# The own rows' K/V projection of unit u+2 ahead of the transposes of unit u's mix, in the first three units

## The chip, the cores and the metric

The kernel runs on the 8 NeuronCores of one Trainium2 chip. Each core takes 128 rows of one of the four sequences: an even core the first half of a sequence, an odd core the second half, with the first half as the rows before it. All cores run one program on their own data, and no core waits for another. The metric is the device time of the slowest core in microseconds (us).

## The reference

The layer is a macaron block in float32: half a linear layer with a low-rank addition (the "ffn"), a mixed attention, and the ffn once more. Cut to what matters:

```python
x = x + 0.5 * ffn(layernorm(x))     # ffn: ((x @ W.T) + (x @ A.T) @ B.T) / norm_of_columns * magnitude
q, k, v = h @ Wq, h @ Wk, h @ Wv    # h = layernorm(x); 32 heads of q, 8 of k and v, 128 wide
o_lin = gla_scan(softmax(q), softmax(k), v, log_sigmoid(k) / 16)   # S = S * exp(g) + k v^T; o = q S
y = sliding_window_attn(rope(q), rope(k), v)                       # window of 64, blocks of 64
x = x + bfloat16(0.5 * y + 0.5 * o_lin) @ Wo
x = x + 0.5 * ffn(layernorm(x))
```

Shapes: x is 4 x 256 x 512; four query heads share one head of k and v.

## The kernel before, in words

The kernel writes the instruction stream of each engine by hand; the engines meet through semaphores. TensorE computes all products and transposes, VectorE (DVE) the rotations, masks, mixes and the scan over the gates, ScalarE (ACT) exponentials, logarithms and copies out of PSUM, GpSimd (POOL) the additions and scalings in SBUF, and SyncE (SP) issues nearly all transfers.

A start-up of about 25 us computes the first ffn. Then a loop runs over 8 **units**; one unit is one K/V head with its four query heads. The output product of a unit runs three units later (`LAG = 3`), so that in units 0, 1 and 2 TensorE has no output products to do; from unit 3 on they stand between the other steps.

What a unit `u` does on TensorE, in the order of its stream (line numbers of the profile, which are those of the helper that records the instruction):

- the K/V projection of unit u+1 for the core's **own** rows (`project_kv(u + 1, (OWN,))`, L324), in all units but the first and the last; for unit 1 it stands ahead of the loop
- the transposes of the rotated k (L367, L368) and q (L374) of unit u, behind waits for `k_roped`, `summed` and `q_roped`
- the K/V projection of unit u+1 for the rows before, **past** (L324)
- the scores of the window (L392), which wait for the copies `qrT` (by ScalarE, L629) and `krT` (by VectorE, L814)
- transposes of the softmaxes of q and k (L399, L405), the first half of q's projection of unit u+2 (L309)
- the scores of the linear part (L426), a transpose (L431), the second half of the q projection (L309)
- the transposes of the next unit's k for its gates (L336), the state's product (L441)
- the four transposes of `mix` (L449): VectorE makes `mix`, the sum of both kinds of scores (L894), in four pieces, each with a count of the semaphore `mixed`
- the products with the state (L459), which wait for `state_copied` from ScalarE (L665), and those with the values (L463), which wait for `m_copied`: VectorE copies the transposed mix to `mT` (`copy_m`, L820)

The projections of one K/V head write one PSUM bank, `kv_bank`, own and past rows in a half each. `project_kv` therefore waits for `k_rotated` and `vmix_made` of the unit before, VectorE's last reads of that bank (`prepare_k`, L776 to L786). VectorE's stream around the mix is: `prepare_k(u+1)`, mix (L894), the maximum of the next q (L754) and its first product (L765), `copy_m` (L820), `erec_k` (L800), the scan `G` (L808, it sets `summed`), the second product of q (L768), in units 1 to 4 a product on `effT` (L834), and the copy `krT` (L814). ScalarE's stream there is: state copies (L664, L665), the gate's exponential and logarithm (L583, L585), `open_gates` (L596 to L603, behind `summed`), the copy of the last output `o_bf` (L612), and `qrT` (L629).

The weights come from HBM by SyncE's queue, in order of its stream: per unit 512 KB of `wkv_raw`, 1024 KB of `wq_raw` and 1024 KB of `wo_raw`, each with two buffers. A load waits until the buffer's last reader is done: `wkv` for `kv_made`, which counts finished past projections, `wq` for `q_made`, `wo` for `wo_lo_made`.

Of the kernel before, what the change touches and what calls it, by code (L numbers as in the profile page):

```python
# [12 lines left out]
P = 128  # L13
B, N, HID = 4, 256, 512
H, KVH, D, W = 32, 8, 128, 64
# [4 lines left out]
KT = HID // P  # L20
# [16 lines left out]
PAST, OWN = 0, 1  # L37
# [25 lines left out]
UNITS = KVH  # L63
HEAD_HALVES = (slice(0, GRP // 2), slice(GRP // 2, GRP))
QBUF = 2
LAG = 3
OBUF = LAG + 1
WARM_UP = 13
# [2 lines left out]
def layer_program(nc, xs, wq, wkv, wo, fwT, lora, mag, consts, out):  # L71
    ctx = ExitStack()
    with ctx:
        def sb(name, shape, dt=F32):
            return ctx.enter_context(nc.sbuf_tensor(name, shape, dt))
# [4 lines left out]
        def sems(name, n=2):  # L80
            return [sem(f"{name}{i}") for i in range(n)]
# [12 lines left out]
        xT = sb("xT", [P, KT, HALVES, P])  # L94
# [2 lines left out]
        rstd = sb("rstd", [P, HALVES])  # L97

        wq_raw = [sb(f"wq_raw{i}", [P, KT, QW]) for i in range(QBUF)]
        wkv_raw = [sb(f"wkv_raw{i}", [P, KT, 2 * D]) for i in range(2)]  # L100
        wo_raw = [sb(f"wo_raw{i}", [P, GRP, HID]) for i in range(2)]
        wo_hi = [sb(f"wo_hi{i}", [P, GRP, HID], F32R) for i in range(OBUF)]
        wo_lo = [sb(f"wo_lo{i}", [P, GRP, HID], F32R) for i in range(OBUF)]
# [47 lines left out]
        kv_made_in = kv_bank[:, :].rearrange("p (t c d) -> p t c d", t=HALVES, c=2)  # L151
# [6 lines left out]
        lora_bank = (state_bank, score_bank, lin_bank, out_bank)  # L158
        sum_bank = state_bank

        x_in, wq_in, wkv_in, wo_in = sems("x_in"), sems("wq_in", QBUF), sems("wkv_in"), sems("wo_in")
        wo_hi_made, wo_lo_made = sem("wo_hi_made"), sem("wo_lo_made")
        ident_in, tables_in, lora_in, mag_in, fw_in = (
            sem("ident_in"), sem("tables_in"), sem("lora_in"), sem("mag_in"), sems("fw_in", KT))
# [12 lines left out]
        q_made, kv_made, kv_copied = sem("q_made"), sem("kv_made"), sem("kv_copied")  # L177
# [22 lines left out]
        @block.sync  # L200
        def _(sp):
            sp.dma_start(x[:, OWN, :], xs[OWN]).then_inc(x_in[OWN], 16)
            for k in range(KT):
                sp.dma_start(effT[:, k, :], fwT[k * P:(k + 1) * P, :]).then_inc(fw_in[k], 16)
            sp.dma_start(half_mag, mag.to_broadcast([P, HID])).then_inc(mag_in, 16)

            def load_wkv(g):
                if g >= 2:

                    sp.wait_ge(kv_made, g - 1)  # L210
                sp.dma_start(wkv_raw[g % 2][:, :, :], wkv[g]).then_inc(wkv_in[g % 2], 16)

            def load_wq(g):

                if g >= QBUF:
                    sp.wait_ge(q_made, g - QBUF + 1)
                sp.dma_start(wq_raw[g % QBUF][:, :, :], wq[g]).then_inc(wq_in[g % QBUF], 16)

            def load_wo(g):
                if g >= 2:  # L220
                    sp.wait_ge(wo_lo_made, (g - 1) * GRP)
                sp.dma_start(wo_raw[g % 2][:, :, :], wo[g]).then_inc(wo_in[g % 2], 16)

            load_wkv(0)
            load_wq(0)
            sp.dma_start(cst[:, C_COS:], consts[:, C_COS:]).then_inc(tables_in, 16)
            load_wkv(1)
            load_wq(1)
            load_wo(0)
            for g in range(KVH):  # L230
                if g + 2 < KVH:
                    load_wkv(g + 2)
                    load_wq(g + 2)
                if g + 1 < KVH:
                    load_wo(g + 1)
            for half in range(2):
                sp.wait_ge(out_copied, half + 1)
                cols = slice(half * HID // 2, (half + 1) * HID // 2)
                sp.dma_start(out[:, cols], out_sb[:, cols]).then_inc(stored, 16)
            sp.wait_ge(stored, 32)  # L240

        @block.tensor
        def _(pe):
# [69 lines left out]
            def project_kv(u, tiles=(OWN, PAST)):  # L313
                if u == 0:
                    pe.wait_ge(ffn_added, 2)
                else:
                    pe.wait_ge(k_rotated, u)
                    pe.wait_ge(vmix_made, u)
                pe.wait_ge(wkv_in[u % 2], 16 * (u // 2 + 1))
                for t in tiles:  # L320
                    if u == 0:
                        pe.wait_ge(xT_made[1], tile_count(1, t))
                    for k in range(KT):
                        mm = pe.matmul(kv_made_in[:, t, :, :], xT[:, k, t, :], wkv_raw[u % 2][:, k, :],  # L324
                                       start=k == 0, stop=k == KT - 1)
                if tiles[-1] == PAST:
                    mm.then_inc(kv_made, 1)
# [32 lines left out]
            for u in range(UNITS):  # L360
                last = u == UNITS - 1

                if 0 < u and not last:
                    project_kv(u + 1, (OWN,))
                pe.wait_ge(k_roped, u + 1)
                pe.wait_ge(summed, u + 1)
# [6 lines left out]
                for h in range(GRP):  # L373
                    i = pe.transpose(turn_bank[:, h * P:(h + 1) * P], rc_q[u % 2][:, h, :], ident)  # L374
# [14 lines left out]
                for n in range(NB):  # L389
                    for hp in range(2):  # L390
                        r = n * 2 + hp
                        mm = pe.matmul(score_bank[:, r * P:(r + 1) * P],  # L392
                                       qrT[:, n, 2 * hp:2 * hp + 2, :].rearrange("p h t -> p (h t)"),
                                       krT[:, WIN_KEYS[n], :], start=True, stop=True)
# [49 lines left out]
                elif LAG <= u and u + 2 < UNITS:  # L444
                    output(u - LAG, range(1, GRP - 1))

                for r in range(ROWS):
                    pe.wait_ge(mixed, u * ROWS + r + 1)
                    i = pe.transpose(turn_bank[:, r * P:(r + 1) * P], mix[:, r, :], ident)  # L449
# [607 lines left out]
```

## Time and profile before

| what | value |
|---|---|
| time, median of 3 runs | 158.12 us (157.97 to 158.84) |
| the profiled execution's own time | 158.39 us |
| its span, slowest core (core 0) | 156.6 us; all cores 155.6 to 156.6 |
| granted TensorE clock, all cores | 0.998 to 1.000 of full speed |
| TensorE (PE) busy | 149.4 us, 95% of the span |
| weight loads (PEld) | 109.9 us, 70%, beside the matmuls |
| VectorE busy | 101.5 us, 65% |
| ScalarE busy | 99.0 us, 63% |
| GpSimd busy | 80.7 us, 52% |
| transfers | 23.96 MB, mean 153 GB/s |
| chain that ended last | PE 75%, DMA 12%, DVE 4%, ACT 4% |

The profile is one execution on the slowest core, times in us from the span's start. The loop begins at about 36 us and a unit takes about 14 us. Matmuls are pipelined: a group's time as shown runs to the end of its last matmul, and the next group starts before that, so what a group costs TensorE is read from start to start. `PE` rows are matmuls and transposes, `PEld` rows the loads of the stationary operand, which run beside them. A float32 matmul shows as several: the eight of L324 are one projection of 128 rows.

### The profile page before, as it was taken

The page shows a single profiled execution, that of the slowest core. Times are in us where ns is not written, and L with a number is a line of the kernel's source. Part 1 is how long each engine was busy: PE and PEld are TensorE (multiplying, and loading weights), DVE is VectorE, ACT ScalarE, POOL GpSimd, SP SyncE. Part 2 cuts the span into 40 slices and gives each one's busy share as a digit, 9 for nine tenths or more (in the row PEclk, how much of TensorE's full clock was granted, in tenths as well). Part 3 has the DMA queues.
Part 4 walks back from the last instruction along what each step waited for, and adds up shares of the span by engine and source line. Part 5 has one row for each costly group of instructions (what it writes and reads, how often), then busy time and mean ns, then how long its engine had stood idle before and what let it go on. Part 6 is the DMA issues. An engine that isn't in the chain of part 4 may idle for free.

```text
span 156.6 us, 2594 instructions; the slowest of 8 cores (155.6 to 156.6 us)
## 1 busy us (share of the span) xinstructions
PE 149.4 (95%) x724; PEld 109.9 (70%) x724; DVE 101.5 (65%) x321; ACT 99.0 (63%) x344; POOL 80.7 (52%) x82
## 2 busy tenths in 40 slices
PE   7999898999999999999999999999999999999992
PEld 7843344759657955866796788688778987776881
DVE  2458872447798299559919972994599587257551
ACT  3153422557977885896788759767967797763130
POOL 3003300352777467866746794668666667576100
PEclk9999999999999999999999999999999999999999
DMA  4889992089990995399179628943600620000001
GB/s 147 192 270 383 328 327 80 0 209 251 316 295 8 276 224 174 80 270 274 50 220 225 231 33 265 231 144 96 176 0 0 182 90 0 0 0 2 4 0 67
DMA packets 5102, 23.96 MB, mean 153 GB/s; under 512 B 576, under 2 KB 960, under 8 KB 3040
## 3 DMA queue, kind: packets, MB, share of 16 engines
q1 hardware_dynamic: 4752, 23.33, 50.7%
q10 hardware_dynamic: 336, 0.46, 1.2%
q8 instruction: 6, 0.10, 0.3%
q14 instruction: 8, 0.07, 0.1%
HBM read 23.53 MB, written 0.26 MB: 152 GB/s over the span
## 4 chain that ended last, share of the span: by engine, by line
PE 75%; DMA 12%; DVE 4%; ACT 4%; issue 1%; SPq 1%; DVEq 0%
PE bank L324 15%; PE bank L309 14%; DMA wq_raw<-wq_dram 6%; DMA effT<-fwT_dram 6%; PE bank L463 5%; PE bank L426 5%; PE bank L345 4%; PE bank L347 4%; PE bank L392 4%; PE bank L459 3%; PE bank L259 3%; PE bank L486 2%; PE bank L449 2%; PE bank L374 2%; PE bank L399 2%
## 5 line engine op out<-in xcount | busy, mean ns | idle before, releaser
L958 POOL TENSOR_TENSOR wo_lo<-wo_raw,wo_hi 128x512 fp32r<-128x512 f32 x32 | 40.5, 1278 | 14.7 <-ACT wo_hi L509 14.5
L309 PE MATMUL bank<-wq_raw,xT 128*128 128x512 f32 x64 | 30.4, 597 | 0.5 <-DMA wq_raw<-wq_dram 0.3
L324 PE MATMUL bank<-wkv_raw,xT 128*128 128x256 f32 x128 | 30.1, 379 | 0.0
L324 PEld LDWEIGHTS bank<-wkv_raw,xT 128*128 128x128 f32 x128 | 23.8, 190 | 3.8 <-issue 1.0
L850 DVE CUSTOM_DVE_ANT_0 sc<-bank,cst 128x128 f32<-128x128 f32 x32 | 7.5, 288 | 20.6 <-PE bank L392 20.6
L509 ACT ACTIVATE wo_hi<-wo_raw 128x512 fp32r<-128x512 f32 x32 | 20.2, 638 | 0.0
L936 POOL TENSOR_TENSOR rc_q<-rc_q,rs_q 128x512 f32<-128x512 f32 x8 | 12.9, 1608 | 14.0 <-DVE rs_q L768 14.0
L309 PEld LDWEIGHTS bank<-wq_raw,xT 128*128 128x128 f32 x64 | 10.9, 190 | 9.4 <-issue 8.7
L345 PE MATMUL bank<-wo_hi,o_r 128*128 128x512 f32 x32 | 15.2, 475 | 0.0
L645 ACT ACTIVATE sc<-sc,scmin 128x128 f32<-128x128 f32 x32 | 12.5, 393 | 2.3 <-DVE scmin L850 2.3
L557 ACT ACTIVATE es_q<-bank,nmax_q 128x128 f32<-128x128 f32 x32 | 11.3, 370 | 3.5 <-DVE rs_q L768 3.5
L347 PE MATMUL bank<-wo_lo,o_r 128*128 128x512 f32 x32 | 12.6, 395 | 0.0
L941 POOL TENSOR_TENSOR rc_k<-rc_k,rs_k 128x256 f32<-128x256 f32 x8 | 5.8, 729 | 12.3 <-DVE rs_k L786 12.3
L426 PEld LDWEIGHTS bank<-kg,qg 128*128 128x128 f32 x64 | 8.1, 191 | 3.0 <-DVE kg L871 2.7
L894 DVE SCALAR_TENSOR_TENSOR mix<-sc,srec,bank 128x128 f32<-128x128 f32 x32 | 9.0, 342 | 1.6 <-DVE bank L884 1.5
L459 PE MATMUL bank<-qg,state 128*128 128x256 f32 x32 | 8.5, 388 | 0.8 <-ACT state L665 0.8
L392 PEld LDWEIGHTS bank<-krT,qrT 128*128 128x128 f32 x64 | 8.4, 192 | 0.8 <-ACT qrT L629 0.2
L426 PE MATMUL bank<-kg,qg 128*128 128x64 f32 (+1 forms) x64 | 8.8, 280 | 0.2 <-DVE kg L871 0.2
L577 ACT ACTIVATE lnk<-bank 128x256 f32<-128x256 f32 x8 | 3.1, 384 | 9.0 <-PE bank L336 9.0
L273 PE MATMUL bank<-ones 128*128 128x128 f32 x40 | 7.7, 365 | 1.0 <-POOL ones L925 1.0
L952 POOL TENSOR_TENSOR es_k<-es_k,erec_k 128x256 f32<-128x256 f32 x8 | 4.9, 614 | 6.9 <-DVE erec_k L800 6.8
L392 PE MATMUL bank<-krT,qrT 128*128 128x128 f32 x64 | 8.4, 275 | 0.0
(121 smaller groups left out, 322.0 us busy)
## 6 DMA issues: line engine op xcount, KB each, us to landing
wq_raw<-wq_dram SPq DMA_DIRECT2D x8, 1024.0 KB, 9.2
wo_raw<-wo_dram SPq DMA_DIRECT2D x8, 1024.0 KB, 6.1
wkv_raw<-wkv_dram SPq DMA_DIRECT2D x8, 512.0 KB, 6.3
effT<-fwT_dram SPq DMA_DIRECT2D x4, 256.0 KB, 7.1
cst<-consts_dram SPq DMA_DIRECT2D x1, 512.0 KB, 12.9
x<-xs_dram SPq DMA_DIRECT2D x1, 256.0 KB, 3.3
x<-xs_dram ACTq DMA_DIRECT2D x1, 256.0 KB, 7.4
mT<-mag_dram SPq DMA_DIRECT2D x1, 256.0 KB, 9.0
```

The costliest lines, as they stand in the source:

```text
L309: mm = pe.matmul(q_bank[:, :], xT[:, k, OWN, :], wq_raw[u % QBUF][:, k, :], start=first, stop=last)
L324: mm = pe.matmul(kv_made_in[:, t, :, :], xT[:, k, t, :], wkv_raw[u % 2][:, k, :], start=k == 0, stop=k == KT - 1)
L345: pe.matmul(out_bank[:, :], o_r[u % OBUF][:, h, :], wo_hi[u % OBUF][:, h, :], start=False, stop=False, skip_group_check=True)
L347: mm = pe.matmul(out_bank[:, :], o_r[u % OBUF][:, h, :], wo_lo[u % OBUF][:, h, :], start=False, stop=u == UNITS - 1 and h == GRP - 1, skip ...
L392: mm = pe.matmul(score_bank[:, r * P:(r + 1) * P], qrT[:, n, 2 * hp:2 * hp + 2, :].rearrange("p h t -> p (h t)"), krT[:, WIN_KEYS[n], :], ...
L426: mm = pe.matmul(lin_bank[:, r * P:r * P + LIN_COLS[n]], qg[:, n, 2 * hp:2 * hp + 2, :].rearrange("p h t -> p (h t)"), kg[:, LIN_KEYS[n]], ...
L459: pe.matmul(parts[n], state[:, n, :], qg[:, n, :, :], start=n == 0, stop=False, skip_group_check=True)
L509: act.activation(wo_hi[g % OBUF][:, h, :], wo_raw[g % 2][:, h, :], ACT.Copy).then_inc(wo_hi_made, 1)
L557: a = act.activation(es_q[u % 2][:, h, :], q_bank[:, h * D:(h + 1) * D], ACT.Exp, bias=nmax_q[u % 2][:, h:h + 1], accum_out=esum_q[u % 2][ ...
L645: a = act.activation(sc[:, r, :], sc[:, r, :], ACT.Exp, scale=-1.0, bias=scmin[:, r:r + 1], accum_out=ssum[:, r:r + 1])
L936: pool.tensor_tensor(rc_q[i][:, :, :], rc_q[i][:, :, :], rs_q[i][:, :, :], ALU.add).then_inc(q_roped, 1)
L958: pool.tensor_tensor(wo_lo[g % OBUF][:, h, :], wo_raw[g % 2][:, h, :], wo_hi[g % OBUF][:, h, :].bitcast(F32), ALU.subtract).then_inc(wo_lo ...
```

## The change

Three things are changed. In units 0, 1 and 2 TensorE issues `project_kv(u + 2, (OWN,))` right ahead of the transposes of `mix`; in units 1, 2 and 3 the projection of unit u+1's own rows no longer stands at the head. Units 4, 5 and 6 keep it at the head, and the one for unit 1 stays ahead of the loop. `wkv_raw` has three buffers instead of two (`KVBUF = 3`), since unit u+2's weights are now read while unit u+1's past rows still have to be projected. And SyncE issues the third `wkv` load ahead of its loop, without a wait; in the loop it loads three units ahead.

```diff
@@ TensorE, the loop
-                if 0 < u and not last:
+                if LAG < u and not last:
                     project_kv(u + 1, (OWN,))
                 pe.wait_ge(k_roped, u + 1)
                 pe.wait_ge(summed, u + 1)
...
                 elif LAG <= u and u + 2 < UNITS:
                     output(u - LAG, range(1, GRP - 1))
 
+                if u < LAG:
+                    project_kv(u + 2, (OWN,))
                 for r in range(ROWS):
                     pe.wait_ge(mixed, u * ROWS + r + 1)
@@ TensorE, project_kv
-                pe.wait_ge(wkv_in[u % 2], 16 * (u // 2 + 1))
+                pe.wait_ge(wkv_in[u % KVBUF], 16 * (u // KVBUF + 1))
@@ SyncE
             def load_wkv(g):
-                if g >= 2:
-                    sp.wait_ge(kv_made, g - 1)
-                sp.dma_start(wkv_raw[g % 2][:, :, :], wkv[g]).then_inc(wkv_in[g % 2], 16)
+                if g >= KVBUF:
+                    sp.wait_ge(kv_made, g - KVBUF + 1)
+                sp.dma_start(wkv_raw[g % KVBUF][:, :, :], wkv[g]).then_inc(wkv_in[g % KVBUF], 16)
...
             load_wo(0)
+            load_wkv(2)
             for g in range(KVH):
+                if g + KVBUF < KVH:
+                    load_wkv(g + KVBUF)
                 if g + 2 < KVH:
-                    load_wkv(g + 2)
                     load_wq(g + 2)
```

TensorE's stream from the end of unit 1 to the scores of unit 2, before. `bank1` is `kv_bank`, `bank2` holds the transposes of q and of the mix, `bank6` the output; the number behind a name is its buffer.

```order
L441 MATMUL bank4<-kv1,k2 128x128
L449 MATMUL bank2<-cst,mix 128x128 x4
L459 MATMUL bank6<-qg,state 128x256 x2
L463 MATMUL bank6<-mT,vmix1 128x256
L463 MATMUL bank6<-mT,kv1 128x256
L324 MATMUL bank1<-wkv_raw1,xT 128x256 x4
L367 MATMUL bank3<-cst,rc_k0 128x128
L368 MATMUL bank3<-cst,rc_k0 128x128
L374 MATMUL bank2<-cst,rc_q0 128x128 x4
L324 MATMUL bank1<-wkv_raw1,xT 128x256 x4
L392 MATMUL bank5<-krT,qrT 128x128 x4
```

The same place now; its line numbers are those of the changed kernel (L444 was L441, L454 was L449, L327 was L324).

```order
L444 MATMUL bank4<-kv1,k2 128x128
L327 MATMUL bank1<-wkv_raw0,xT 128x256 x4
L454 MATMUL bank2<-cst,mix 128x128 x4
L464 MATMUL bank6<-qg,state 128x256 x2
L468 MATMUL bank6<-mT,vmix1 128x256
L468 MATMUL bank6<-mT,kv1 128x256
L370 MATMUL bank3<-cst,rc_k0 128x128
L371 MATMUL bank3<-cst,rc_k0 128x128
L377 MATMUL bank2<-cst,rc_q0 128x128 x4
L327 MATMUL bank1<-wkv_raw0,xT 128x256 x4
L395 MATMUL bank5<-krT,qrT 128x128 x4
```

The first row of L324 has gone from behind L463 to ahead of the transposes of `mix`; the weights it reads are those of unit 3 in buffer 0 of three. Nothing else changed places on TensorE, and the streams of VectorE, ScalarE and GpSimd are the same as before.

SyncE's stream from the second `wkv` load on, before:

```order
L211 DMA wkv_raw1<-wkv_dram 128x1024
L217 DMA wq_raw1<-wq_dram 128x2048
L222 DMA wo_raw0<-wo_dram 128x2048
L211 DMA wkv_raw0<-wkv_dram 128x1024 [waits kv_made]
L217 DMA wq_raw0<-wq_dram 128x2048 [waits q_made]
L222 DMA wo_raw1<-wo_dram 128x2048
```

And now:

```order
L212 DMA wkv_raw1<-wkv_dram 128x1024
L218 DMA wq_raw1<-wq_dram 128x2048
L223 DMA wo_raw0<-wo_dram 128x2048
L212 DMA wkv_raw2<-wkv_dram 128x1024
L212 DMA wkv_raw0<-wkv_dram 128x1024 [waits kv_made]
L218 DMA wq_raw0<-wq_dram 128x2048 [waits q_made]
L223 DMA wo_raw1<-wo_dram 128x2048
```

One `wkv` load stands behind the first `wo` load without a wait; the load that waits for `kv_made` is that of unit 3 instead of unit 2.

## Rows read from the trace of the kernel before

**Rows 1.** Waits of TensorE's matmuls (PE) and weight loads (PEld), 40 to 81 us: who waited, for whom, sum, times, longest

```profile
PE bank L459 <- ACT state L665: 0.8, 3, 0.3
PE bank L309 <- DMA wq_raw<-wq_dram: 0.3, 1, 0.3
...
PEld bank L463 <- DVE mT L820: 1.4, 3, 0.5
```

**Rows 2.** TensorE's timeline, unit 1 to 2: start, length, line, operation, idle before

```profile
59.49 0.89 PE L449 MATMUL bank<-cst,mix 128*128 128x128 f32 x4
60.63 1.13 PE L459 MATMUL bank<-qg,state 128*128 128x256 f32 x4 [0.24 <-ACT state L665]
61.85 0.70 PE L463 MATMUL bank<-mT,vmix 128*128 128x256 f32 x2
...
62.82 1.89 PE L324 MATMUL bank<-wkv_raw,xT 128*128 128x256 f32 x8
...
64.77 0.60 PE L374 MATMUL bank<-cst,rc_q 128*128 128x128 f32 x4
65.20 1.89 PE L324 MATMUL bank<-wkv_raw,xT 128*128 128x256 f32 x8
66.93 1.05 PE L392 MATMUL bank<-krT,qrT 128*128 128x128 f32 x8
...
68.48 1.88 PE L309 MATMUL bank<-wq_raw,xT 128*128 128x512 f32 x4
```

**Rows 3.** The same of unit 3, where output products stand in between

```profile
89.68 1.03 PE L459 MATMUL bank<-qg,state 128*128 128x256 f32 x4
90.55 0.59 PE L463 MATMUL bank<-mT,vmix 128*128 128x256 f32 x2
...
91.41 1.89 PE L324 MATMUL bank<-wkv_raw,xT 128*128 128x256 f32 x8
```

**Rows 4.** VectorE's timeline, end of unit 1

```profile
58.88 1.12 DVE L894 SCALAR_TENSOR_TENSOR mix<-sc,srec,bank 128x128 f32<-128x128 f32 x4 [0.21 <-DVE bank L884]
...
60.52 0.68 DVE L765 TENSOR_TENSOR rc_q<-bank,cst 128x512 f32<-128x512 f32 x1
61.12 0.68 DVE L820 COPY mT<-bank 128x512 f32<-128x512 f32 x1
61.72 0.16 DVE L800 RECIPROCAL erec_k<-esum_k 128x2 f32<-128x2 f32 x1
61.93 0.69 DVE L808 TENSOR_TENSOR_SCAN G<-bank,lnk 128x256 f32<-128x256 f32 x1
...
63.19 1.16 DVE L834 TENSOR_TENSOR effT<-effT,colscale 128x512 f32<-128x512 f32 x1
64.97 0.36 DVE L814 COPY krT<-bank 128x192 f32<-128x192 f32 x1 [0.62 <-PE bank L368]
```

**Rows 5.** ScalarE's timeline, unit 1 and the head of unit 2

```profile
55.08 0.40 ACT L645 ACTIVATE sc<-sc,scmin 128x128 f32<-128x128 f32 x1 [0.18 <-DVE scmin L850]
...
59.47 0.38 ACT L577 ACTIVATE lnk<-bank 128x256 f32<-128x256 f32 x1 [1.14 <-PE bank L336]
...
62.66 0.20 ACT L596 ACTIVATE mids<-G 128x2 f32<-128x2 f32 x1 [0.81 <-DVE G L808]
...
64.12 0.57 ACT L612 ACTIVATE o_bf<-bank 128x512 bf16<-128x512 f32 x1
65.40 0.60 ACT L629 ACTIVATE qrT<-bank 128x512 f32<-128x512 f32 x1 [0.71 <-PE bank L374]
...
67.18 0.22 ACT L557 ACTIVATION_READ_ACCUMULATOR es_q<-bank,nmax_q 128x1 f32 x1
```

**Rows 6.** Two stretches (busy times by engine, clock, DMA share, GB/s); the page's transfer issues

```profile
27.40:31.00 3.60, 3.36 (x16) 2.68 (x15) 1.65 (x4) 1.85 (x9) 1.27 (x1) 1.00 0.00 0
31.00:40.50 9.50, 9.31 (x46) 6.64 (x45) 5.37 (x17) 6.48 (x26) 3.62 (x5) 1.00 0.85 235
...
wq_raw<-wq_dram SPq DMA_DIRECT2D x8, 1024.0 KB, 9.2
```

More of the change, by code:

```diff
@@ L65 @@
 QBUF = 2
+KVBUF = 3
 LAG = 3
@@ L99, in layer_program @@
         wq_raw = [sb(f"wq_raw{i}", [P, KT, QW]) for i in range(QBUF)]
-        wkv_raw = [sb(f"wkv_raw{i}", [P, KT, 2 * D]) for i in range(2)]
+        wkv_raw = [sb(f"wkv_raw{i}", [P, KT, 2 * D]) for i in range(KVBUF)]
         wo_raw = [sb(f"wo_raw{i}", [P, GRP, HID]) for i in range(2)]
@@ L159, in layer_program @@
         sum_bank = state_bank
-        x_in, wq_in, wkv_in, wo_in = sems("x_in"), sems("wq_in", QBUF), sems("wkv_in"), sems("wo_in")
+        x_in, wq_in, wkv_in, wo_in = sems("x_in"), sems("wq_in", QBUF), sems("wkv_in", KVBUF), sems("wo_in")
         wo_hi_made, wo_lo_made = sem("wo_hi_made"), sem("wo_lo_made")
@@ L323, in project_kv @@
                     for k in range(KT):
-                        mm = pe.matmul(kv_made_in[:, t, :, :], xT[:, k, t, :], wkv_raw[u % 2][:, k, :],
+                        mm = pe.matmul(kv_made_in[:, t, :, :], xT[:, k, t, :], wkv_raw[u % KVBUF][:, k, :],
                                        start=k == 0, stop=k == KT - 1)
```

## The prediction

> **What bounds the kernel now.** I read the two lists of waits of TensorE first [rows 1], then its instructions in the order of time in one unit that waits [rows 2] and in one that doesn't [rows 3], and last those of VectorE and ScalarE beside them [rows 4, 5]. In the window from 40 to 81 us, which holds the first three units of the loop, TensorE's matmuls waited three times for the state (0.8 us in sum, longest 0.3) and once for a transfer of `wq_raw` (0.3 us), and the weight load of the last group three times for the copied mix `mT` (1.4 us) [rows 1]. Elsewhere in the unit its instructions follow each other to a tenth. So TensorE is the bound, and what it idles at these places is paid in full at the end.
>
> The size of the idling comes from the spacing of starts. In unit 1 the four transposes of `mix` (L449) start at 59.49 and the next group (L459) at 60.63: 1.14 us. Four transposes that wait for nothing take 65.20 - 64.77 = 0.43 [rows 2]. So 0.71 is lost: the last `mix` is made at 58.88 + 1.12 = 60.00 [rows 4], so the transposes wait for it, and L459 then waits 0.24 more for the state. From L459 to the K/V projection it takes 62.82 - 60.63 = 2.19, in unit 3 without a wait 91.41 - 89.68 = 1.73 [rows 2, 3]. So 0.46 more is lost, to `copy_m`, which ends at 61.12 + 0.68 = 61.80, 0.05 ahead of L463 at 61.85. That copy is late by VectorE's own queue: the product at 60.52 ends at 61.20, when the transposes have long been done [rows 4]. **Lost in this unit: 1.17 us.** Both waits stand three times in [rows 1], once in each of units 0, 1 and 2; at most 3 x 1.17 = 3.5 us is there to be had. In unit 3 a part of the output product stands at this place and the waits are gone.
>
> **What the change moves.** Eight matmuls (two rows of four in the order; 62.82 + 1.73 = 64.55, by the spacing 66.93 - 65.20 of the same eight forms) go from the head of units 1, 2 and 3 to the place ahead of the `mix` transposes of units 0, 1 and 2. No matmul is added or taken away. Two terms follow: the wait ahead is covered, and the cover at the head is gone.
>
> I follow unit 1 in the times of before [rows 2, 4, 5]:
> - 59.49: the projection starts at once. What it waits for, `k_rotated` and `vmix_made` of unit 2, is made by VectorE ahead of the first `mix` at 58.88. It ends at 59.49 + 1.73 = 61.22.
> - 61.22: the transposes; `mix` was ready at 60.00. L459 at 61.22 + 0.43 = 61.65; the state, for which it waited until 60.63, is ready. Its two waits cost nothing now.
> - The last transpose ends at 61.22 + 0.60 = 61.82. VectorE is free since 61.20, so `copy_m` runs from about 61.86 (a semaphore takes 0.04 or 0.05: 61.80 to 61.85 above, and 62.62 to 62.66 between `G` and `mids`) to 62.54. L463 could start at 61.65 + 0.87 (90.55 - 89.68, [rows 3]) = 62.52 and starts at about 62.59. Each such wait also shows the first weight load: L459 lasts 1.13 behind its wait and 1.03 in unit 3, so 0.10. The two L463 groups are done at 62.59 + 0.10 + 0.86 (91.41 - 90.55) = 63.55.
> - 63.55: the head of unit 2, now without a projection. Its first transpose needs `summed`. `erec_k` starts 0.60 behind the start of `copy_m` (61.72 - 61.12), at 62.46, lasts 0.16; the scan `G` follows at about 62.62, 0.69 later than in before, and ends at 63.31. That is 0.2 us early: no wait, but this margin was 64.55 - 62.62 = 1.9 us before.
> - Six transposes take 65.20 - 64.55 = 0.65 (64.55 is the end of the projection, above); the projection of the past rows starts at 64.20 (before: 65.20) and ends at 65.93. **By TensorE alone the scores (L392) start 66.93 - 65.93 = 1.0 us sooner.**
> - What is late next is ScalarE. Behind `G` it makes the gates and copies the last output: from `mids` at 62.66 to the end of `o_bf` at 64.12 + 0.57 = 64.69, then it waits 0.71 for TensorE before it copies `qrT` [rows 5]. All of this moves back by 0.69: `o_bf` ends at 65.38, `qrT` runs from 65.38 to 65.98, and the scores start at about 66.02, with 0.1 for the weight load that is bare behind a wait. The gain is 66.93 - 66.12 = 0.81. Back to back ScalarE starts up to 0.1 before the earlier instruction's end, so 0.81 to 0.9.
> - The other input of the scores, `krT`, stands on VectorE behind the product `effT`: 63.19 + 0.69 + 1.16 = 65.04, then the copy: 0.36, so 65.40. It is hidden by 0.5 us.
>
> **Does ScalarE's delay grow from unit to unit?** It now ends `qrT` 0.05 before the scores where it had 66.93 - 66.00 = 0.93. It has 0.18 of idle time ahead of its exponentials and 1.14 ahead of L577 in each unit [rows 5], together more than the 0.9 by which it is late, so each unit starts afresh. In between, `project_q` (L309, 68.48) stands 1.55 behind the scores and needs the exponentials of q, which end at 67.18 + 0.22 = 67.40, 2.00 behind the start of `qrT`. Behind the change it starts at least 0.60 + 0.05 + 1.55 = 2.20 behind that start: 0.2 us of margin, no wait.
>
> **Transfers.** `wkv` of unit 2 is issued with the first loads instead of behind a wait for `kv_made`; the row of SyncE behind it then loads unit 3's in its place, with the same wait and the same 512 KB ahead of the `wq` transfer for which TensorE waited 0.3 us [rows 1, 6]. From 27.40 to 31.00 no byte moves in before [rows 6], so the early transfer has its own time and is landed long before 45 us. All later `wkv` loads keep their wait, and SyncE's last `wkv` leaves earlier, with nothing behind it that would be late. I price the transfers at nothing; from both sides: if the 0.3 us went, 0.3 faster; if the early 512 KB lay in the way of the start-up's loads, 0.52 MB at the 235 GB/s of the stretch from 31.0 to 40.5, 2.2 slower. I take nothing, since its issue stands behind all of them on SyncE, and the wait for `kv_made` is the next thing there, so no issue is held up either.
>
> **The sum.** Three boundaries of 0.81 to 0.9 are 2.4 to 2.7; I take 2.5 us, as the two short waits will not all be paid in full. The terms come from one execution of 158.39 us (span 156.6 and 1.8 around it), which becomes 155.9; the median of before is 158.12, 0.27 less, so the forecast is 158.12 - 2.5 = **155.6 us**. Its own range: 3 x 1.0 with the 0.3 of the transfer gives 154.8; at 0.6 a boundary, 156.3.
>
> **A rule of the skill against the change.** VectorE's product `effT`, with both inputs in SBUF, takes 1.16 us where `copy_m` and the product `rc_q` from PSUM take 0.68 [rows 4]. The Trainium skill (GPSIMD Engine Reference, section Specifications) says that GpSimd's SBUF interfaces are shared with VectorE, with contention where a VectorE instruction has two SBUF inputs. By that rule only `effT` among these can slow further when the change puts it beside other work of GpSimd, and its 0.5 us of cover would have to go first; the sum stays. It speaks against the last rival below, whose price would need the copy and the scan to slow too.
>
> **The rivals.**
> - *ScalarE takes the place of the wait.* The chain from the end of the `mix` transposes over `copy_m`, `G`, the gates and `o_bf` to `qrT` comes out 0.3 to 0.5 longer than by single rows, or `project_q` waits too as its margin of 0.2 is gone. For: the chain is as long as TensorE's own work, to 0.1 us. Against: every link is a measured duration. Each boundary then gives 0.3 to 0.6: 157.2 to 156.3, about 156.8.
> - *No change.* TensorE comes sooner and waits for transfers: `wq` takes 9.2 us in the middle [rows 6], and later units may lack the slack that 2.5 us takes from them. Against: only one transfer is waited for in [rows 1], and the `wq` loads move with `q_made`, hence with TensorE. A wait of 2.5 us would give 158.1. Here also belongs that the projection doesn't fill the gap.
> - *Slower.* Place: VectorE between the `mix` transposes and `krT`. If the shifted instructions all slow beside GpSimd as `effT` does against `rc_q` (1.16 / 0.68 = 1.7), `copy_m` and `G` cost 0.95 more, `rs_q` (from the end of `G` at 62.62 to 63.19, 0.57) 0.40 and `effT` as much again as it is over 0.68, 0.48: `krT` ends at 65.40 + 1.83 = 67.2 instead of under 65.9, and the scores start at 67.3, 0.4 later than before. Three times: 158.1 + 1.2 = 159.3. It decides from where `krT` ends 1.5, or `qrT` 0.8, later than I reckon. Against: `copy_m` and `G` stand in the rows at 0.68 and 0.69 with GpSimd at work.
>
> **How the numbers follow.** Forecast 0.66, ScalarE's wait 0.16, no change 0.10, slower 0.08. What a measurement here can tell from no change is 0.5%, 0.8 us: the first two are faster by more (0.82), the third within (0.10), the last slower (0.08). The range from 154.7 to 157.1 takes the forecast's own range, a tenth more below it, and the larger part of the first rival.
>
> **What would show it.** In the changed trace the eight matmuls at the end of units 0, 1, 2 start right behind L441's successor, the `mix` transposes behind them take 0.43 to the next group, and no wait for the state is left; `copy_m` waits for TensorE by 0.6, `G` starts 1.4 behind the transposes' start; ScalarE's 0.71 ahead of `qrT` is gone and TensorE's scores wait by 0 to 0.2. From score to score units 0-1, 1-2 and 2-3 are shorter by 0.8 to 0.9 each, and everything from unit 4 on keeps its spacing. I am wrong if the head's first transpose waits for `summed`, if `qrT` ends much behind 66.0 in the times above, or if the first 40 us change.

## The result, and the profile after

| | before | after |
|---|---|---|
| first measurement, median | 158.44 us (4 runs) | 156.38 us (156.14 to 157.12, 4 runs) |
| ratio to before, 95% interval | | 0.9876 [0.9835, 0.9917] |
| the same kernel in two later groups | 158.16, 158.04 us | 155.44, 155.41 us; ratio 0.9819 [0.9798, 0.984] and 0.9831 [0.9807, 0.9854] |
| span of the profiled execution, slowest core | 156.6 us | 154.5 us |
| spans of its cores | 155.6 to 156.6 | 151.8 to 154.5, six of eight at 153.1 to 153.4 |
| TensorE busy | 149.4 us, 95% | 147.8 us, 96% |

(The 158.44 us are the three runs of the table above, with their median of 158.12, and a fourth of 158.77.)

The change makes the kernel 2.1 us faster in its first measurement and 2.6 to 2.7 us faster in the two later ones. (Where a die ran at a lower clock, the run is left out of the ratios.)

What answers to [rows 2] in the changed kernel: TensorE's timeline of the slowest core (core 7), start, length, line, operation. L454 was L449, L464 was L459, L468 was L463, L395 was L392.

```profile
59.45 1.89 PE L327 MATMUL bank<-wkv_raw,xT 128*128 128x256 f32 x8
61.18 0.60 PE L454 MATMUL bank<-cst,mix 128*128 128x128 f32 x4
61.62 1.03 PE L464 MATMUL bank<-qg,state 128*128 128x256 f32 x4
62.57 0.70 PE L468 MATMUL bank<-mT,vmix 128*128 128x256 f32 x2
63.10 0.59 PE L468 MATMUL bank<-mT,kv 128*128 128x256 f32 x2
63.53 0.27 PE L370 MATMUL bank<-cst,rc_k 128*128 128x128 f32 x1
...
64.19 1.89 PE L327 MATMUL bank<-wkv_raw,xT 128*128 128x256 f32 x8
65.92 1.05 PE L395 MATMUL bank<-krT,qrT 128*128 128x128 f32 x8
```

The transposes of the mix take 0.44 to the next group (1.14 before), and no idle time stands in front of L464. What is left is 62.57 - 61.62 = 0.95 where 0.87 do, and a first group of 0.70 instead of 0.59: L468 still waits a little for the copy `mT`.

VectorE beside it, which answers to [rows 4]:

```profile
61.82 0.69 DVE L825 COPY mT<-bank 128x512 f32<-128x512 f32 x1 [0.66 <-PE bank L454]
62.43 0.15 DVE L805 RECIPROCAL erec_k<-esum_k 128x2 f32<-128x2 f32 x1
62.50 0.67 DVE L813 TENSOR_TENSOR_SCAN G<-bank,lnk 128x256 f32<-128x256 f32 x1
...
63.73 1.32 DVE L839 TENSOR_TENSOR effT<-effT,colscale 128x512 f32<-128x512 f32 x1
64.97 0.34 DVE L819 COPY krT<-bank 128x192 f32<-128x192 f32 x1
```

And ScalarE, which answers to [rows 5]:

```profile
63.20 0.20 ACT L601 ACTIVATE mids<-G 128x2 f32<-128x2 f32 x1 [1.40 <-DVE G L813]
...
64.67 0.57 ACT L617 ACTIVATE o_bf<-bank 128x512 bf16<-128x512 f32 x1
65.14 0.58 ACT L634 ACTIVATE qrT<-bank 128x512 f32<-128x512 f32 x1
```

`copy_m` now waits for TensorE, the scan starts 0.07 behind `erec_k`, and ScalarE goes from `o_bf` to `qrT` without the 0.71 of idle time. `qrT` ends at 65.72 and `krT` at 65.31; the scores start at 65.92 and wait for neither.

The list of TensorE's waits from 25 to 85 us, which answers to [rows 1]: the state is gone from it, the transfer has grown.

```profile
PE bank L312 <- DMA wq_raw<-wq_dram: 0.8, 1, 0.8
...
PEld bank L468 <- DVE mT L825: 1.0, 3, 0.3
```

I read the start of the first q product (which tells how late the start-up was) and the starts of the scores of units 0 to 3 on every core. These are the numbers the rest goes by:

| core | first q product | scores, unit 0 to 1 | 1 to 2 | 2 to 3 | scores of unit 3 to the end | wait for wq in unit 0 |
|---|---|---|---|---|---|---|
| before, core 0 (slowest) | 22.21 | 14.31 | 14.02 | 14.02 | 75.60 | 0.25 |
| before, core 2 | 21.99 | 14.43 | 14.03 | 14.02 | 75.50 | 0.70 |
| before, core 4 | 21.33 | 14.30 | 14.02 | 14.02 | 75.60 | none |
| after, core 0 | 21.89 | 13.39 | 13.04 | 13.04 | 75.69 | none |
| after, core 4 | 20.47 | 13.39 | 13.04 | 13.05 | 75.46 | none |
| after, core 7 (slowest) | 22.61 | 13.89 | 13.04 | 13.04 | 75.50 | 0.76 |

The three units give 0.91 + 0.98 + 0.98 = 2.87 us on a core that doesn't wait for a transfer. The slowest core of this execution lost 0.50 of it in unit 0, where the wq transfer came late (13.89 instead of 13.39), and its start-up was 0.40 later than that of the slowest core of before. 2.87 - 0.50 - 0.40 + 0.10 (the rest of the kernel) = 2.07, the 2.1 us between the two spans. In each of the four executions of this first measurement the slowest core, core 7 in three and core 2 in one, is 0.9 to 1.5 us behind the next one (spans of 154.3 to 155.3 against 153.4 to 153.8). Only one of the four was traced, so what its core 7 lost is shown for that one alone.

### The profile page after: what moved, and what is told of

Its sections match the earlier page's. It is cut to its first block, busy times and chain, and to the rows that moved or that the text cites. A ratio compares the mean times of both kernels' runs of the same rounds, so it can differ in the third digit from the quotient of the medians.

```text
span 154.5 us, 2594 instructions; the slowest of 8 cores (151.8 to 154.5 us)
## 1 busy us (share of the span) xinstructions
PE 147.8 (96%) x724; PEld 109.1 (71%) x724; DVE 101.4 (66%) x321; ACT 98.0 (63%) x344; POOL 80.7 (52%) x82
## 4 chain that ended last, share of the span: by engine, by line
PE 78%; DMA 13%; DVE 4%; SPq 1%; issue 1%; ACT 1%; DVEq 0%
PE bank L327 16%; PE bank L312 15%; DMA wq_raw<-wq_dram 6%; DMA effT<-fwT_dram 6%; PE bank L429 5%; PE bank L468 5%; PE bank L464 4%; PE bank L348 4%; PE bank L350 4%; PE bank L395 4%; PE bank L454 3%; PE bank L262 3%; PE bank L491 2%; PE bank L377 2%; PE bank L402 2%; PE bank L444 1%
## 5 line engine op out<-in xcount | busy, mean ns | idle before, releaser
L327 PE MATMUL bank<-wkv_raw,xT 128*128 128x256 f32 x128 | 30.1, 379 | 0.0
L327 PEld LDWEIGHTS bank<-wkv_raw,xT 128*128 128x128 f32 x128 | 23.5, 190 | 3.6 <-issue 1.0
L429 PEld LDWEIGHTS bank<-kg,qg 128*128 128x128 f32 x64 | 8.1, 191 | 2.9 <-DVE kg L876 2.3
L395 PEld LDWEIGHTS bank<-krT,qrT 128*128 128x128 f32 x64 | 8.3, 191 | 1.0 <-ACT qrT L634 0.2
L429 PE MATMUL bank<-kg,qg 128*128 128x64 f32 (+1 forms) x64 | 8.7, 279 | 0.2 <-DVE kg L876 0.2
L262 PE MATMUL bank<-effT,xT 128*128 128x512 f32 x16 | 7.7, 605 | 1.0 <-ACT xT L500 0.7
L395 PE MATMUL bank<-krT,qrT 128*128 128x128 f32 x64 | 8.4, 275 | 0.0
```

The lines of the kernel that those rows point to most:

```text
L262: mm = pe.matmul(ffn_bank[t][:, :], xT[:, k, t, :], effT[:, k, :], start=k == 0, stop=k == KT - 1)
L395: mm = pe.matmul(score_bank[:, r * P:(r + 1) * P], qrT[:, n, 2 * hp:2 * hp + 2, :].rearrange("p h t -> p (h t)"), krT[:, WIN_KEYS[n], :], ...
L429: mm = pe.matmul(lin_bank[:, r * P:r * P + LIN_COLS[n]], qg[:, n, 2 * hp:2 * hp + 2, :].rearrange("p h t -> p (h t)"), kg[:, LIN_KEYS[n]], ...
```

## Is it the wait for wq, or the early wkv load?

Two theories for the part that was missing in the first measurement. **W**: the changed order no longer takes up a wait for wq in unit 0. **E**: the 512 KB of wkv issued with the first loads make the start-up late. Four kernels ran as one group on one chip.

The changed kernel once more:

> The changed kernel once more, as the yardstick of this group. Between the scores of units 0, 1, 2 and 3 TensorE gained 0.98 us each in the first trace (13.04 instead of 14.02 from unit 1 to 2), 2.9 in sum, while the time fell by 2.1. Theory W (the wq wait): the transfer of wq for unit 2 is waited for on the slowest core (0.76 us there), and the stalls ahead of the mix, which used to take such a wait up, are gone. Theory E (early load): the 512 KB of wkv issued with the first loads make the start-up later on some core (its first q projection at 22.6 instead of 22.2 us). Both expect 156.2 to 156.6 us here, ratio 0.987.

Measured: 155.44 us, ratio 0.9819 [0.9798, 0.984]; both expectations of the time missed it by 0.8. In its profiled execution the clock of core 0 read 0.52 from 16 to 18 us, its first q product starts only at 24.63, and it isn't used; of the other seven cores six have 13.40 to 13.46 from unit 0 to 1 and one, with a wait of 0.48, has 13.61. So the missing part isn't a property of the kernel that shows each time.

The transfers of before with TensorE's new order:

```diff
             def load_wkv(g):
-                if g >= KVBUF:
-                    sp.wait_ge(kv_made, g - KVBUF + 1)
+                if g >= 2:
+                    sp.wait_ge(kv_made, g - 1)
...
-            load_wkv(2)
             for g in range(KVH):
-                if g + KVBUF < KVH:
-                    load_wkv(g + KVBUF)
                 if g + 2 < KVH:
+                    load_wkv(g + 2)
                     load_wq(g + 2)
```

> TensorE's order of the changed kernel with three wkv buffers, but SyncE issues all transfers in the order and behind the waits of the kernel before (wkv of unit 2 behind kv_made, not with the first loads). Theory W: as the changed kernel, 156.3, within 0.3 us. Theory E: 0.4 to 0.9 us faster than the changed kernel, 155.6, and the start-up of the slowest core back at 22.2 us.

Measured: 155.23 us, ratio 0.9813 [0.9794, 0.9832]. Against the yardstick of its group that is no difference. In its profiled execution the cores have 13.39 or 13.40, then 13.04 or 13.05 twice: with the old transfers TensorE's order makes the whole shortening of the units.

The new transfers with TensorE's old order (the moved call undone, three buffers and the early load kept):

> TensorE's order of the kernel before, with the three buffers and the transfers of the changed kernel. Theory W: as the kernel before, within 0.3 us. Theory E: 0.4 to 0.9 us slower than the kernel before.

Measured: 158.09 us in 12 runs, ratio 0.9998 [0.9979, 1.0016]. **The early load costs nothing that 0.2% would show, and the whole gain comes from TensorE's order.** In the profiled execution its cores have 14.30 or 14.31, then 14.02 twice, as in before. E falls in both directions.

wq ahead of wkv:

```diff
             for g in range(KVH):
-                if g + KVBUF < KVH:
-                    load_wkv(g + KVBUF)
                 if g + 2 < KVH:
                     load_wq(g + 2)
+                if g + KVBUF < KVH:
+                    load_wkv(g + KVBUF)
```

> The changed kernel, but in SyncE's loop the wq load of unit g+2 stands ahead of the wkv load of unit g+3, so wq of unit 2 is issued at about 27 us (q_made) instead of behind kv_made at 31 us and no longer stands behind 512 KB. Theory W: no core waits for wq in unit 0, the slowest core gains its 0.5 to 0.8 us: 155.6 to 155.9, ratio to before 0.983. Theory E: as the changed kernel, within 0.3 us.

Measured: 155.17 us, ratio 0.981 [0.9792, 0.9828]; 0.27 us from its yardstick, inside the intervals. W had forecast a gain of 0.5 to 0.8 us here, and the time doesn't show it: the yardstick itself had already come out 0.8 us lower than W had assumed. The kernel ran again with another yardstick:

> The changed kernel with wq ahead of wkv in SyncE's loop, once more: no core waits for wq, unit 0 to 1 is 13.39 on all cores; 0 to 0.3 us faster than the yardstick, since only a core that waits more than 0.26 us for wq loses anything.

Measured: 155.41 us, the same as that yardstick (155.41). The traces are clearer than the times: in both profiled executions none of the 8 cores waits for wq, and the spacing from unit 0 to 1 is 13.38 or 13.39 on all 16; with wkv ahead, some core waits in most executions. But only a wait on the core that ends last costs time, and it mostly falls on another core.

## What a late wq costs in either order

The load of wo for unit 1 was put ahead of that of wq for unit 2, in both kernels (the wkv load stays in front):

```diff
             for g in range(KVH):
...
+                if g == 0:
+                    load_wo(1)
                 if g + 2 < KVH:
                     load_wq(g + 2)
-                if g + 1 < KVH:
+                if 0 < g and g + 1 < KVH:
                     load_wo(g + 1)
```

> The kernel before, with the 1024 KB load of wo for unit 1 ahead of the wq load of unit 2 in SyncE's stream, so this wq lands some 3 to 4 us later. Theory W (in the kernel before, the stall ahead of the mix takes up a wait for wq; in the changed one nothing does): of a wait of D the kernel before pays D less about 1.0. With D near 3.3 it is 2.3 slower than before, 160.4.

> The changed kernel with the same delayed wq load. Theory W: it pays the whole wait D, 3.3 us, so it is 158.7 us and its distance to the kernel before with the same delay (previous run) shrinks from 2.8 to 1.8 us. Rival (a wait for a transfer costs both the same, and the 0.85 us that the first measurement lacked was the start-up alone): the distance stays 2.8.

Measured: 162.03 us (160.26 to 162.7) for the old order, ratio 1.0159 [1.0078, 1.0239]; 159.93 for the new, ratio 1.0052 [1.0014, 1.0089]. The distance is 2.1 us by the medians and 1.7 by the ratios, with an interval of about 0.3 to 3.1 (estimate from the two intervals), so these times can't tell 1.8 from 2.8. They are also blurred by falls of the clock, on which more in the last section. The cores of the profiled executions give the law itself. Taken up is the wait less what the spacing from unit 0 to 1 grew over 14.30 (old order) or 13.39 (new order):

| order, core | wait for wq | unit 0 to 1 | taken up |
|---|---|---|---|
| old, core 2 of before | 0.70 | 14.43 | 0.57 |
| old, wq late, core 5 | 1.09 | 14.83 | 0.56 |
| old, wq late, core 4 | 2.40 | 16.14 | 0.56 |
| old, wq late, core 3 | 2.91 | 16.66 | 0.55 |
| new, wq late, core 7 | 0.61 | 13.73 | 0.27 |
| new, core 7 of after | 0.76 | 13.89 | 0.26 |
| new, wq late, core 5 | 1.04 | 14.17 | 0.26 |

So W is right in its direction and wrong in its size. The old order takes up 0.57 us of such a wait at most, not 1.0, and the new one 0.26, not nothing: the new order pays 0.3 us more, and for the small waits of before (0.25, 0.37) the old one paid nothing. The reason lies in the order of the work. The `mix` needs the scores of L426, which stand behind the q product that waits; so most of the idling ahead of the mix moves along with the wait. The old order with 2.91 us of wait still shows it (core 3, timeline; L395 is L392 of before, L429 L426, L452 L449, L462 L459, L466 L463 and L327 L324):

```profile
38.31 1.05 PE L395 MATMUL bank<-krT,qrT 128*128 128x128 f32 x8
...
42.94 1.96 PE L312 MATMUL bank<-wq_raw,xT 128*128 128x512 f32 x4 [2.91 <-DMA wq_raw<-wq_dram]
44.73 1.05 PE L429 MATMUL bank<-kg,qg 128*128 128x64 f32 x8
...
47.89 0.60 PE L452 MATMUL bank<-cst,mix 128*128 128x128 f32 x4
49.02 1.13 PE L462 MATMUL bank<-qg,state 128*128 128x256 f32 x4 [0.54 <-ACT state L668]
49.99 0.59 PE L466 MATMUL bank<-mT,vmix 128*128 128x256 f32 x2
...
50.85 1.89 PE L327 MATMUL bank<-wkv_raw,xT 128*128 128x256 f32 x8
```

And unit 0 of before on core 5, which doesn't wait for wq:

```profile
37.70 1.05 PE L392 MATMUL bank<-krT,qrT 128*128 128x128 f32 x8
...
41.37 1.16 PE L426 MATMUL bank<-kg,qg 128*128 128x64 f32 x8 [0.24 <-DVE kg L871]
...
44.63 0.83 PE L449 MATMUL bank<-cst,mix 128*128 128x128 f32 x4
45.77 1.13 PE L459 MATMUL bank<-qg,state 128*128 128x256 f32 x4 [0.30 <-ACT state L665]
46.92 0.70 PE L463 MATMUL bank<-mT,vmix 128*128 128x256 f32 x2
...
47.89 1.89 PE L324 MATMUL bank<-wkv_raw,xT 128*128 128x256 f32 x8
```

The transposes of the mix no longer wait with wq late (0.60 long, as without a wait), but L462 still waits for the state, 0.54 instead of 0.30, and it stands 1.13 behind them as before (1.14). What is taken up lies at two other places. From the window's scores to the mix transposes the late case takes 9.58 instead of 6.93, 2.65 more for a wait of 2.91: 0.26 is taken up, where L426 otherwise waits for VectorE's `kg`. From the transposes to the projection it takes 2.96 instead of 3.26: 0.30 more is taken up, the wait for the copy `mT`. The new order has the first of these waits too and takes up the same 0.26; the second it has covered already.

## Is the gain made where it was reckoned?

One unit only:

```diff
-                if LAG < u and not last:
+                if 1 < u and not last:
                     project_kv(u + 1, (OWN,))
...
-                if u < LAG:
+                if u < 1:
                     project_kv(u + 2, (OWN,))
```

> The changed kernel, but only unit 0 issues the projection of unit 2 ahead of its mix transposes; units 2 and 3 keep it at their heads. If each boundary pays by itself: a third of the gain of TensorE's order, 1.0 us faster than before (0.98 from score to score of unit 0 to 1, the other spacings at 14.02), 157.2 us. If the delay that ScalarE has behind the change had to be paid back later, the first boundary would show its gain and unit 1 would be longer than 14.02.

Measured: 157.46 us (156.75 to 158.4), ratio 0.9897 [0.9843, 0.995]; on all cores that don't wait for wq 13.40 or 13.41 from unit 0 to 1, then 14.01 or 14.02 twice. By the ratio that is 1.6 us, where the spacing gives 0.9; the interval holds both. Each unit pays by itself, and ScalarE's delay is not paid back later.

Half of the projection at each place (the k steps 0 and 1 ahead of the transposes, 2 and 3 at the head; `project_kv` takes the k steps as a third argument):

```diff
-                if LAG < u and not last:
+                if 0 < u <= LAG:
+                    project_kv(u + 1, (OWN,), range(KT // 2, KT))
+                elif LAG < u and not last:
                     project_kv(u + 1, (OWN,))
...
                 if u < LAG:
-                    project_kv(u + 2, (OWN,))
+                    project_kv(u + 2, (OWN,), range(0, KT // 2))
```

> Of each moved projection two of the four k steps (0.86 us) stand ahead of the mix transposes, the other two stay at the head of the next unit. By the rows of before the transposes then start at 60.36 with mix ready at 60.00, so that wait is covered; copy_m starts at 61.20 when VectorE is free and L463 waits for it until about 61.93, 0.27 and 0.10 for the weight load. Gain 0.79 instead of 0.98 per unit, 2.4 in sum: 155.8 us. If the gain were in proportion to what is moved, it would be 0.5 per unit, 156.7.

Measured: 155.43 us, ratio 0.9789 [0.9735, 0.9843]; spacings 13.45, 13.16, 13.15, that is 0.86 for units 1 and 2 where 0.79 was reckoned. TensorE's timeline (core 6):

```profile
58.36 1.03 PE L327 MATMUL bank<-wkv_raw,xT 128*128 128x256 f32 x4
59.23 0.60 PE L456 MATMUL bank<-cst,mix 128*128 128x128 f32 x4
59.67 1.03 PE L466 MATMUL bank<-qg,state 128*128 128x256 f32 x4
60.72 0.70 PE L470 MATMUL bank<-mT,vmix 128*128 128x256 f32 x2
```

And the copy on VectorE:

```profile
59.99 0.68 DVE L827 COPY mT<-bank 128x512 f32<-128x512 f32 x1
```

(L456 was L449 of before, L466 L459, L470 L463.) Half of the work covers the wait for the mix and the state completely (0.44 from L456 to L466). The rest is `copy_m`, which now starts when VectorE is free, without a wait: 60.72 - 59.67 = 1.05 where 0.87 do. The gain isn't in proportion to what is moved; it is the idle time that is covered.

## Where moving it costs

The same move in units 3, 4 and 5, where there is no idling:

```diff
-                if LAG < u and not last:
-                    project_kv(u + 1, (OWN,))
...
-                if u < LAG:
+                if u + 2 < UNITS:
                     project_kv(u + 2, (OWN,))
```

> The projection of the own rows of unit u+2 stands ahead of the mix transposes in all units 0 to 5, and at no head. Units 3 to 5 have output products there and no stall, so nothing is to be gained. To be lost: behind unit 5 VectorE has the sums over effT (2.8 us) between the scan and the copy krT; it starts that row 1.7 us later, krT is ready at about 125.3 in the times of before, where the scores start at 124.64, so the scores of unit 6 wait 0.6 to 0.75 us. Expected: 0.7 slower than the yardstick, 156.1 us; the spacing from unit 5 to 6 at 15.2 to 15.3, the others unchanged. Rival (the new place is better or equal everywhere): within 0.2 us of the yardstick.

Measured: 156.59 us against 155.41 of the yardstick, ratio 0.9902 [0.9874, 0.993]:

> The changed kernel once more, the yardstick of this group: 155.4 us, from score to score 13.39, 13.04, 13.04, and 14.56 between the later units.

The yardstick gave 155.41 us; its spacings are 13.40 or 13.41, then 13.04 or 13.05 twice. In the kernel with all units moved, the three first spacings are the same, and from there to the end it takes 76.41 to 76.50 instead of 75.44 to 75.71. TensorE's timeline of core 1 shows the place, the scores of units 5 and 6:

```profile
107.47 1.05 PE L393 MATMUL bank<-krT,qrT 128*128 128x128 f32 x8
...
122.93 1.13 PE L393 MATMUL bank<-krT,qrT 128*128 128x128 f32 x8 [0.74 <-issue]
```

And VectorE's, ahead of the latter:

```profile
117.65 0.69 DVE L823 COPY mT<-bank 128x512 f32<-128x512 f32 x1 [1.89 <-PE bank L452]
118.26 0.16 DVE L803 RECIPROCAL erec_k<-esum_k 128x2 f32<-128x2 f32 x1
118.33 0.67 DVE L811 TENSOR_TENSOR_SCAN G<-bank,lnk 128x256 f32<-128x256 f32 x1
118.92 0.73 DVE L771 TENSOR_TENSOR rs_q<-bank,cst 128x256 f32<-128x256 f32 x2
119.57 3.00 DVE L844 TENSOR_TENSOR colscale<-colscale,effT 128x512 f32<-128x512 f32 x2
122.49 0.34 DVE L817 COPY krT<-bank 128x192 f32<-128x192 f32 x1
```

`copy_m` waits 1.89 us for TensorE, the two sums stand behind it, `krT` ends at 122.83, and the scores start at 122.93. The profile puts TensorE's 0.74 down to "issue", but the copy that ends 0.10 before it is what it needed. The spacing is 15.46 instead of 14.56: 0.90 lost, where 0.6 to 0.75 was expected, as the two sums took 3.00 instead of the 2.80 they took before. The time is 1.2 us over the yardstick, where 0.7 was forecast; in the profiled execution the slowest core also waited 0.71 for wq in unit 0, which cost it 0.4 (spacing 13.84). This is the mechanism of the slower rival, VectorE between the transposes and `krT`, at a place where its queue is long enough for it.

## A version that beats both

wq ahead of wkv, and the projection split around the transposes: two k steps ahead of them, two behind, so that `copy_m` is covered too.

```diff
                 if u < LAG:
-                    project_kv(u + 2, (OWN,))
+                    project_kv(u + 2, (OWN,), range(0, KT // 2))
                 for r in range(ROWS):
                     pe.wait_ge(mixed, u * ROWS + r + 1)
                     i = pe.transpose(turn_bank[:, r * P:(r + 1) * P], mix[:, r, :], ident)
                 i.then_inc(m_turned, 1)
+                if u < LAG:
+                    project_kv(u + 2, (OWN,), range(KT // 2, KT))
```

> With wq first. Two of the four k steps of the moved projection ahead of the mix transposes, the other two right behind them, ahead of the products with the state. The transposes start 0.87 sooner (60.32 where mix is ready at 59.96), copy_m starts at 61.16 when VectorE is free, and is done 0.6 us before L468 asks. The wait of 0.08 and the bare weight load of 0.10 in front of L468 go: spacing 12.86 instead of 13.04 and 13.21 instead of 13.39, 0.5 us faster than the run with wq first, 154.7 us.

Measured: 154.50 us (154.44 to 154.59), ratio to before 0.977 [0.9753, 0.9787]. That is 3.5 us under before. The run with wq first had 155.41 and a ratio of 0.9827 [0.9805, 0.9848]: 0.9 by the medians, 0.53 by the spacings, which are 13.21 or 13.22, 12.86, 12.86 on all cores, as reckoned. TensorE (core 1):

```profile
58.16 1.03 PE L327 MATMUL bank<-wkv_raw,xT 128*128 128x256 f32 x4
59.03 0.60 PE L454 MATMUL bank<-cst,mix 128*128 128x128 f32 x4
59.46 1.03 PE L327 MATMUL bank<-wkv_raw,xT 128*128 128x256 f32 x4
60.33 1.03 PE L466 MATMUL bank<-qg,state 128*128 128x256 f32 x4
61.19 0.59 PE L470 MATMUL bank<-mT,vmix 128*128 128x256 f32 x2
```

From the projection's start to the last group shown nothing waits: the first L470 group is 0.59 long, without the bare weight load. The 0.4 us that the medians give beyond the spacings is of the size of the start-up's scatter: in the two profiled executions the slowest core's first q product starts at 22.29 with wq first and at 21.98 here.

## Why the prediction came out as it did

- **The stalls and their size: right.** Each unit of 14.02 held 1.17 us of idling by the rows; the split version gets 14.02 - 12.86 = 1.16 of it. Unit 0, which was taken as alike, held a little less: its rows of before (shown for core 5) give 0.71 and 3.26 - 1.14 - 1.73 = 0.39, in sum 1.10, and the split version gets 14.31 - 13.22 = 1.09. This is why the change brings 0.91 there and 0.98 in the other two.
- **The steps of TensorE: right to 0.05 us.** Forecast for the changed unit 1, in the times of before: transposes at 61.22, L459 at 61.65, L463 at 62.59, the head at 63.55, the past projection at 64.20, the scores by TensorE alone at 65.93. Measured, in that execution's times, which lie 0.04 lower: 61.18, 61.62, 62.57, 63.53, 64.19, 65.92. The head does not wait for `summed`.
- **ScalarE as the next limit: wrong by 0.2 us, and with it the term "0.81 to 0.9 per boundary".** It is 0.91, 0.98 and 0.98. I had `qrT` end 4.76 behind the start of the transposes (65.98 - 61.22); it ended 4.54 behind it (65.72 - 61.18). The scan starts 0.07 behind the start of `erec_k`, not 0.16, and `qrT` starts 0.47 behind the start of `o_bf`, not at its end 0.57 behind it. So the scores waited for nothing, and the units gave nearly the 1.0 us that had been reckoned by TensorE alone. I had named ScalarE's overlap and put it into the upper end only; that of VectorE I had left out. The sum of 2.4 to 2.7 should have been 2.87.
- **The transfers at nothing: wrong on one core in the first measurement.** TensorE had waited 0.25 us for wq on the core I read, and I took this as unchanged. The cost of the same transfer is another one after the change: the old order took up to 0.57 us of it, the new one takes 0.26. On core 7 a wait of 0.76 cost 0.50. A look at the other cores of before would have shown waits of 0.37 and 0.70, and that the latter cost 0.13 only.
- **The early load costs nothing: right**, by the run with the new transfers and the old order.
- **The rivals.** ScalarE's wait and the slower case did not happen; "no change" did not either. The slower case's mechanism is real, but in units 0 to 2 it lacks the sums: `krT` ended 0.6 before it was needed.
- **The rule on the shared interfaces.** It said that only `effT` could slow further: `effT` went from 1.16 to 1.32, while the scan, which has GpSimd's `es_k` beside it in both kernels, stayed (0.69, now 0.67) [rows 4]. The trace agrees with the Trainium skill (GPSIMD Engine Reference, section Specifications). `copy_m` (0.68, now 0.69) says nothing on this: GpSimd is idle beside it in both traces (60.89 to 61.95 before, 60.92 to 62.66 after), so the prediction's argument that it stands in the rows "with GpSimd at work" was a misreading. GpSimd is at work through all of `effT` in both, so which part of the 0.16 is due to what stands beside it isn't shown.
- **The sum.** Forecast 2.5 off and 155.6 us; measured 2.1 and 156.38 first, 2.6 to 2.7 and 155.4 later. In the one execution of the first measurement that was traced, the gain was lowered by a late core. That the forecast came close is thus partly luck: two errors of opposite sign, one in the size of the units' gain and one in the transfer, lie inside a total that looks close.

What stays open: why the start-up of the slowest core was at 22.61 in the first execution. Over all traced executions the first q product starts between 20.5 and 23.3 us (24.63 on the one core whose clock had fallen in the start-up), in either order and with either transfers, so it is taken as scatter and not as shown.

## What to carry to other kernels

Work moved into a stall is worth the idle time it covers, not its own length, and it must leave behind enough cover where it stood: follow both queues from the old place to the next wait, and look for a unit where the other engine's queue is longer. When one engine has become the bound without gaps, waits that used to be partly hidden cost more; read them on all cores, since the slowest one sets the time. A wait in front of both the transposes and the product behind them asks for work in two pieces.

## What the runs showed of the hardware

- **TensorE's clock behind a long wait.** In the new order with the late wq, five cores waited 2.5 to 3.6 us, and the unit grew by more than that (core 0: wait 2.53, spacing 17.32, which is 3.93 over 13.39, where 2.53 - 0.26 = 2.27 would be expected). The granted clock fell to half, the 1.2 GHz level, behind the wait, and came back within 5 us. Stretches of core 0: length, busy times of the five engines, clock, DMA share, GB/s.

```profile
40.00:42.00 2.00, 0.03 (x1) 0.06 (x1) 1.99 (x9) 2.00 (x10) 2.00 (x2) 1.00 0.96 293
42.00:44.00 2.00, 2.00 (x4) 1.00 (x5) 1.13 (x6) 0.79 (x5) 0.80 (x2) 0.75 1.04 330
44.00:46.00 2.00, 2.00 (x9) 1.49 (x7) 0.00 (x0) 0.00 (x0) 0.00 (x0) 0.50 0.76 254
46.00:48.00 2.00, 2.00 (x7) 1.14 (x7) 1.32 (x6) 0.80 (x2) 0.50 (x1) 0.90 0.00 0
```

  Before the fall TensorE had been idle from 39.4 to 42.0. In the traced execution of the old order no core's clock fell, though core 3 was idle from 40.0 to 42.9 and waited 2.91 us. This isn't a difference of the two orders: in the other five executions of the old order with the late wq, which were not traced, 4 to 7 cores have a mean clock of 0.979 to 0.989, and 0.989 is what the five cores here show. So a wait of 2.3 to 2.9 us cost nothing beyond itself on six cores of one execution, and one of 2.5 to 3.6 us cost 1.7 us more (1.66 to 1.68) on each of five cores of another; what decides between the two isn't shown.
- **A first group behind a wait** is 0.11 us longer: L468 of the changed kernel 0.70, L470 of the version that splits the projection around the transposes 0.59.
